# A different order of the work ahead of the loop on four engines, in an attention plus expert-layer kernel

### What does this kernel compute?

```python
x = L0_attn_x                                   # (8, 512, 128) float32
xn = _layernorm(x)
# attention: 16 heads of 8 features, relative positions, layer norm of its own inside
q, k, val = xn2 @ Wq + bq, xn2 @ Wk + bk, xn2 @ Wv + bv
p  = sinusoids @ Wpos
AC = einsum('bihd,bjhd->bhij', q + u, k)        # content scores
BD = _relative_shift(einsum('bihd,jhd->bhij', q + v, p))
attn = softmax((AC + BD) / sqrt(128));  out = (attn @ val) @ Wf + bf
# experts: 8 of width 344, silu(x1) * x3 @ W2[e], weighted by the top 2 of 8 router weights
x = x + attention(xn) + experts(xn)
```

### What was edited?

TensorE: `angles(0)` stands behind the first products for q and k, ahead of those for q of group 2 and p. `diagonals(0)` stands ahead of the content and turned scores of unit 0. Both scores of unit 1 and `angles(1)` stand ahead of the position scores. The dummy products go from 7 + 3 + 1 to 3. VectorE: the key slot stands behind the rotation's sum, and the placing of the diagonals and the first score addition ahead of the slots qv and qu of group 2. ScalarE: `turn_high(0)` stands ahead of the p hold, the first exponential ahead of the qu hold of group 2. GpSimd: the second half of the first weight split waits for the rotation's sum.

```diff
@@ gpsimd, split_w13(e)
                 pool.wait_ge(s["w13_hi"], e + 1)
+                if e == 0:
+                    pool.wait_ge(s["angle_sum"], 1)
                 pool.tensor_tensor(w13[:, 1, r, :], wstage[:, e % WST, :], w13[:, 0, r, :],
@@ scalar
             hold_high(2, "qv")
+            turn_high(0)
             hold_high(2, "p")
-            turn_high(0)
-            hold_high(2, "qu")
             act.wait_ge(s["v_mm"], 1)
             act.activation(vv[:, :, :, 0:HD], v_ps[:, :].rearrange("p (t h d) -> p t h d", h=H, d=HD),
                            ACT.Copy).then_inc(s["v_hi"], 1)
+            softmax_exp(0)
+            hold_high(2, "qu")
             evac_scores(0)
             evac_scores(1)
...
-                if step < UNITS:
+                if 0 < step < UNITS:
                     softmax_exp(step)
@@ tensor
             project_k(0)
+            angles(0)
             pe.wait_ge(s["x2Tq_made"], 1)
             project_q(2)
             pe.wait_ge(s["wp4_made"], 1)
             project_p(2)
-            angles(0)
             pe.wait_ge(s["slot_k"], 1)
...
-            keep_busy(ac_ps, 7)
-            content_scores(0)
+            keep_busy(ac_ps, 3)
             pe.wait_ge(s["edge_set"], 1)
             pe.wait_ge(s["enc_in"], 16)
+            diagonals(0)
+            content_scores(0)
             turned_scores(0)
-            diagonals(0)
+            angles(1, -1)
+            content_scores(1)
+            turned_scores(1)
             pe.wait_ge(s["x_lo"], 1)
             position_scores(0)
             position_scores(1)
-            keep_busy(tp_ps[0], 3)
             position_scores(evac_at[0])
-            angles(1, -1)
-            keep_busy(tp_ps[0], 1)
...
-                if step + 1 < UNITS:
+                if 0 < step < UNITS - 1:
                     content_scores(step + 1)
                 if step + 1 in evac_at:
                     position_scores(evac_at[step + 1])
-                if step + 1 < UNITS and turned(step + 1):
+                if 0 < step < UNITS - 1 and turned(step + 1):
                     turned_scores(step + 1)
@@ vector
             make_slot(0, "qv")
-            make_slot(0, "k")
             turn_products(0)
             dve.wait_ge(s["angle_sin"], 1)
             V.tensor_tensor(turn_a, turn_a, turn_b, ALU.add).then_inc(s["angle_sum"], 1)
-            make_slot(0, "qu")
+            make_slot(0, "k")
             dve.wait_ge(s["angle_hi"], 1)
             V.tensor_tensor(turned_q[:, 0, 1, 0:S], turn_a, turned_q[:, 0, 0, 0:S], ALU.subtract).then_inc(s["angle_lo"], 1)
+            make_slot(0, "qu")
             make_slot(2, "p")
+            place_diagonals(0)
+            add_scores(0)
             make_slot(2, "qv")
-            make_slot(2, "qu")
             dve.wait_ge(s["x_hi"], 1)
             V.tensor_tensor(xnT[:, 1, :], x1T_ps[:, :], xnT[:, 0, :], ALU.subtract).then_inc(s["x_lo"], 1)
+            make_slot(2, "qu")
             V.tensor_copy(wr_hl[:, 0, :], wr_sb).then_inc(s["wr_hi"], 1)
             dve.wait_ge(s["wr_hi"], 1)
             V.tensor_tensor(wr_hl[:, 1, :], wr_sb, wr_hl[:, 0, :], ALU.subtract).then_inc(s["wr_lo"], 1)
-            place_diagonals(0)
             for step in range(0, LAST + 1):
-                if step < UNITS:
+                if 0 < step < UNITS:
                     add_scores(step)
```

### Where does the old version spend its time?

One profiled execution on the slowest core, in us unless ns is written; L12 is line 12 of the kernel. 1 busy time (PEld: TensorE's weight loads), 2 busy tenths in 40 slices (PEclk: granted clock), 3 DMA queues, 4 the chain that ended last, 5 costly groups with the idle time before them and its releaser, 6 DMA issues.

```text
span 207.0 us, 4998 instructions; the slowest of 8 cores (202.1 to 207.0 us)
## 1 busy us (share of the span) xinstructions
PE 181.7 (88%) x1741; PEld 121.6 (59%) x1741; DVE 152.9 (74%) x332; ACT 139.8 (68%) x264; POOL 127.5 (62%) x173
## 2 busy tenths in 40 slices
PE   7697989996399999998889899989989999989864
PEld 2243446653276676674477486665667677756653
DVE  0648977878858859867976977777868978779752
ACT  2665464896527966787568776857678956588841
POOL 8555057485633790979893985979895946354300
PEclk9969999999759999999699999999999999999995
DMA  5992032765976464107253617065003250000001
GB/s 124 276 289 89 0 147 60 277 133 161 200 148 206 112 196 136 71 1 253 54 204 105 203 35 263 14 203 185 22 2 127 81 206 0 3 2 0 3 0 51
DMA packets 8175, 24.03 MB, mean 116 GB/s; under 512 B 1176, under 2 KB 4184, under 8 KB 6104
## 3 DMA queue, kind: packets, MB, share of 16 engines
q1 hardware_dynamic: 7864, 23.45, 37.2%
q10 hardware_dynamic: 288, 0.28, 0.6%
HBM read 15.06 MB, written 8.67 MB: 115 GB/s over the span
## 4 chain that ended last, share of the span: by engine, by line
PE 57%; DVE 19%; issue 8%; ACT 7%; POOL 5%; DMA 2%; DVEq 0%; ACTq 0%; POOLq 0%
PE bank L735 11%; PE bank L703 9%; PE bank L688 7%; PE bank L674 6%; PE bank L747 6%; PE bank L716 4%; DVE PTl L966 3%; DVE hb L997 3%; PE bank L659 3%; PE bank L662 3%; DMA acc<-x 2%; ACT hb L532 2%; PE bank L615 2%; PE bank L619 2%; DVE hb L1005 1%
## 5 line engine op out<-in xcount | busy, mean ns | idle before, releaser
L521 ACT ACTIVATE bdr<-bdr,nmax 128x512 f32<-128x512 f32 x64 | 46.2, 722 | 20.7 <-DVE nmax L959 20.4
L966 DVE TENSOR_TENSOR PTl<-bank,PTh 128x512 f16<-128x512 f32 x64 | 43.6, 683 | 2.9 <-ACT PTh L526 2.8
L703 PE MATMUL bank<-tab,bdr 128*128 128x128 f32 x256 | 39.7, 279 | 5.7 <-DVE PTl L966 5.2
L526 ACT ACTIVATE PTh<-bank 128x512 f16<-128x512 f32 x64 | 37.5, 588 | 4.2 <-PE bank L703 4.0
L703 PEld LDWEIGHTS bank<-tab,bdr 128*128 128x128 f32 x256 | 29.5, 143 | 17.7 <-issue 12.8
L735 PE MATMUL bank<-xnT,w 128*128 128x512 f16 (+1 forms) x144 | 36.3, 390 | 2.2 <-DVE placed L921 1.2
L389 POOL TENSOR_SCALAR hh<-hb 128x512 f16<-128x512 f32 (+1 forms) x24 | 14.8, 615 | 27.2 <-DVE hb L1005 26.3
L392 POOL TENSOR_TENSOR hl<-hb,hh 128x512 f16<-128x512 f32 (+1 forms) x24 | 27.8, 1158 | 2.0
L674 PE MATMUL bank<-slot_k,slot_qu 32*128 32x512 f16 x64 | 24.8, 387 | 4.4 <-DVE nmax L959 3.5
L959 DVE CUSTOM_DVE_ANT_0 bdr<-bank,placed 128x512 f32<-128x512 f32 x32 | 22.0, 689 | 8.5 <-PE bank L688 8.0
L959 DVE CUSTOM_DVE_ANT_0 bdr<-bank,bdr 128x512 f32<-128x512 f32 x32 | 21.9, 684 | 4.2 <-PE bank L674 3.9
(11 more groups left out here) (135 smaller groups left out, 332.4 us busy)
## 6 DMA issues: line engine op xcount, KB each, us to landing
scratch<-bdw SPq DMA_DIRECT2D x8, 1026.0 KB, 8.0
bdr<-scratch SPq DMA_DIRECT2D x8, 1024.0 KB, 5.0
wstage<-W SPq DMA_DIRECT2D x8, 344.0 KB
w2stage<-W SPq DMA_DIRECT2D x8, 128.0 KB
trig_sb<-trig SPq DMA_DIRECT2D x1, 640.0 KB, 8.0
enc<-encoded SPq DMA_DIRECT2D x1, 513.0 KB, 10.2
w2stage<-W SPq DMA_DIRECT2D x8, 44.0 KB
tab<-table SPq DMA_DIRECT2D x1, 320.0 KB, 6.6
```

The source lines that it names most:

```text
L521: act.activation(e, e, ACT.Exp, bias=nmax[:, k % GU:k % GU + 1], scale=-1.0).then_inc(s["exp_done"], 1)
L526: act.activation(PTh[:, k % PTR, :], turned_bank(k)[:, :], ACT.Copy).then_inc(s["hi_made"], 1)
L703: mm = pe.transpose(turned_bank(k)[:, c * P:(c + 1) * P], scores_of(k)[:, c * P:(c + 1) * P], idf)
L966: V.tensor_tensor(PTl[:, k % PTR, :], turned_bank(k)[:, :], PTh[:, k % PTR, :], ALU.subtract).then_inc(s["lo_made"], 1)
```

### How long did it take before?

| what | value |
|---|---|
| time, median of 3 runs | 211.66 us (209.34, 211.66, 218.14) |
| profiled execution, span of the slowest core | 207.0 us (cores 202.1 to 207.0) |
| TensorE busy | 181.7 us, 88% |
| VectorE busy | 152.9 us, 74% |
| ScalarE busy | 139.8 us, 68% |
| GpSimd busy | 127.5 us, 62% |
| slot on VectorE, L898 (at 18.94 us) | 0.74 us |
| low half of the normalised x on VectorE, L1033 (at 22.24 us) | 0.68 us |
| score bank to SBUF on ScalarE, L510 | 599 ns mean of 32 |
| exponential on ScalarE, L521 | 722 ns mean of 64 |
| score addition on VectorE, L959 | 689 ns mean of 32 |
| diagonal products on TensorE, L659 and L662 (the first at 21.04, the last to 22.55 us) | 24 instructions |

### Faster or slower?

Run time went up by 2.1%.

The kernel after takes 214.94 us, median of 7 runs, against 210.21 us before; the ratio is 1.021, 95% interval 1.016 to 1.026.

A forecast was written before the change was run, and what follows sets the result against it. VectorE was taken to bound the kernel (busy 5.78 of 6 us). The head start is spent by step 1, the third step begins about 0.6 us later, partly absorbed: +0.4 us, predicted 211.4 us, range 208.5 to 214.3.

The forecast's parts named there:

- The earlier rotation and first addition: TensorE and VectorE before the loop: rotation multiplies from 15.0 us instead of 16.37, first addition from 22.6 instead of 24.74.
- The sum: VectorE, the rotation's sum: with GpSimd held back it was to take 0.7 us instead of 1.33.
- The idle time of over 1 us: VectorE ahead of the first placing: it was to idle over 1 us, the placing running from about 21.1 to 22.6.
- a head start of 2 us: VectorE's rotation: earlier start and shorter sum give back 2.0 us, of which the moved key slot costs 0.75.
- the position scores follow 1.8 us late: TensorE: slot qv and low half of x end near 24.8 us, so position scores start 1.8 us after 22.98.
- The first expert's result: TensorE to ScalarE: the first expert's products were to reach ScalarE near 28.0 us instead of 27.39.
- the rival: TensorE, loop's start: waits with fewer dummies lower its clock, delay carries through every step, about 216 us; over 2% slower 0.06.
- the loop absorbs some: Loop after the third step, which begins about 0.6 us later: some may be absorbed, leaving +0.4 us.

### Why was the prediction wrong?

The prediction was no measurable change, +0.4 us to 211.4 us, with 6% for slower by over 2%. (Added to the 211.66 us that stood ahead of it, +0.4 gives 212.1; this slip changes nothing below.) The kernel took 214.94 against 210.21 us, a ratio of 1.021 (1.016 to 1.026), 0.6 us above the range of 208.5 to 214.3. The main cause is that the change starts the position scores of the second group of heads, and the first expert's products behind them on TensorE, 3.94 us later (12.70 us behind the first slot of each core instead of 8.76, medians). With the position scores put ahead of the first placing again on three engines, and the hold that they wait for back in its place, they started at 8.76 us and 3.4 of the 4.7 us by which the end had slipped in the traces were gone. The delay of the fourth score addition fell from 4.2 to 1.8 us, and those 1.8 us are the sum of what the early rotation alone (0.5) and the fewer dummy products alone (1.3) cost.

- **The earlier rotation and first addition: right on core 0.** The placing was expected near 21.1 us and the first addition near 22.6, and they start at 21.06 and 22.68 us on core 0. The sum took 0.69 us, as taken (0.7). But the 0.64 us gained there exist on core 0 alone: on the seven other cores of the kernel before the sum took 0.69 to 0.75 us already, and by medians over the cores the first addition came 1.4 us earlier and not 2.06. The idle time of over 1 us that VectorE was to have ahead of the placing was 0.46 us on core 0.
- **That this is a head start of 2 us: it bought nothing.** With the early rotation alone the kernel took 210.63 us, ratio 1.000 (0.996 to 1.004). The low half of the rotation was given no cost of its own. It took 1.50 us on core 0, against 0.69 before, beside the subtraction that GpSimd, held back until the sum, now does there. The key slot, which had stood in idle time of VectorE, moved onto the chain for 0.75 us.
- **That the position scores follow 1.8 us late: the step that failed.** Placing and addition ahead of them were counted, and put the end of the low half of x near 24.8 us. A wait was not: a qv slot of a later group waits for the qu hold of its group too, and the change puts that hold behind the first exponential, which waits for the first addition. The addition, the exponential, the hold and the slot so became one serial chain, with VectorE idle for 1.52 us. The low half of x ended at 26.26 us, and the position scores started 3.34 us late on core 0. The first expert's result was expected at ScalarE near 28.0 us; it was there at 30.94. With this hold alone put back, the kernel took 212.72 us, ratio 1.011 (1.003 to 1.020), and the fourth addition came 1.6 us earlier.
- **The clock: named as the rival; it came true, as the smaller part.** On core 0 it fell from 1.00 to 0.50 in the stretch from 24 to 34 us, and the first expert's six products took 2.74 instead of 1.46 us. Part of this is the change's cut of dummy products from 11 to 3: with only that cut, in the old order, the kernel took 212.35 us, ratio 1.013 (1.0001 to 1.026), and five of eight cores fell to the low clock early. The 1.85 us for which TensorE idles while it waits for the low half of x did not bring it: they began at 24.47 us, after the fall near 24.25. With the hold put back they were gone, the clock fell all the same, and the longest idle time in the 5 us ahead of the fall was 0.65 us. The Trainium skill, page "TensorE: Matmul & The Clock Gate", section "A second HAM failure mode: psum-queue depth-cycling", tells of another kernel in which short idle times between groups of products were frequent enough for the clock to go back and forth between its two levels. This trace agrees as far as it goes: idle times of 0.65 and 0.25 us stood ahead of one fall to the low level and one return.
- **What the clock was worth: about 1 us, not the 4 us of the rival's 216.** With dummies added that kept the clock full on six of eight cores, the fourth addition came 1.1 us earlier. Over the timed runs the mean time of a core went from 209.6 to 208.7 us (205.3 before the change), and with the hold put back as well from 207.5 to 206.7, while the time at the low clock went from 23.8 to 15.8 us and from 20.4 to 13.7. So 0.8 to 0.9 us of it reach the end. The intervals of these kernels' ratios overlap, so the size is uncertain. In all, the early delay splits at the fourth addition into 1.6 us of the hold, 1.1 us of the clock, and 1.5 to 1.6 us that remain with both repaired (ratio then 1.008, 1.003 to 1.013). Of these 0.5 us stand in the kernel with the early rotation alone; the other 1.0 us is by subtraction, and is put down to the placing and the addition ahead of the position scores.
- **That the loop absorbs some: wrong.** The delay of 4.2 us at the fourth addition is 4.7 us at the end. The work within each step is ordered in one line per engine, and the delayed expert product stands in that line; that this is why nothing is absorbed was not tested.

### What carries over to other kernels?

Before moving an instruction ahead, list what its new place puts behind it on every engine, and read each moved instruction's waits in the code, also the ones that never cost time in the old trace: a wait that was free before can close a serial chain over three engines. An early first result is worth nothing if the loop's second piece of work pays for it. Dummy products are part of the order: price their removal as a change of its own. Judge the clock over several executions and all cores: one trace can hide what dummies are worth. And read a row of the old trace on all cores before a gain is built on it, as the sum's 1.33 us stood on one core of eight.

### What did the runs show of the hardware that was not expected?

- GpSimd and VectorE stand in each other's way when both read two operands from SBUF. In the kernel after, the low half of the rotation starts at 17.85 us, GpSimd's subtraction runs from 17.30 to 18.79, and the low half ends at 19.35, 0.56 us behind that end, as if it had only run then. In the kernel before it was the sum, 1.33 us at 17.69, beside GpSimd's addition (17.20 to 18.47 us), with 0.55 us left behind its end. Holding GpSimd back until the sum moved this cost on core 0 and brought it to others: the low half took 1.49 or 1.50 us on five cores of the kernel after, where it took 0.69 to 1.21 before. The Trainium skill, page "SBUF — State Buffer", section "Who interferes with whom", says that such a VectorE instruction and a GpSimd instruction that reads SBUF exclude each other for the whole instruction; the two traces agree.
- The time at the low clock varies from core to core and from execution to execution of one kernel. In the kernel before the low stretch that lies 39 to 48 us behind the first slot lasts 3.4 us on five cores and 6.8 us on three of one execution, and over 21 timed runs a core spends between 6.8 and 29.2 us at 0.50. What sets this is not settled by these runs.
- A low clock cost far less here than its length. With dummy products added to the kernel after, a core spent 8.0 us less at 0.50 and took 0.9 us less, the time of the dummies included.
